# The order of work inside a step of the second attention, and the place of its first queries and keys

## What was changed

On TensorE the queries and keys of group 0 come before the last `down0`, and the queries of each later group at the end of the step before, ahead of the second product with the values. The values come right after the energies, the second energies later. ScalarE and VectorE follow: queries and keys are treated first; `add_attention1` comes behind the first `elu_plus_one`; all of `collect0` comes behind `state1`; parts of the routing move to other places in the step.

```diff
 # TensorE
             for n in range(NTILES + 1):
                 ...
                 next_layer(n)
+                if n == NTILES:
+                    q_of(0)
+                    k_of(0)
                 if n >= 1:
                     down0(n - 1)
             def q_of(g):
                 if g >= 1:
                     pe.wait_ge(v1_ready, g)
-                pe.wait_ge(xT_ready, NG + columns_before(1, g + LEAD))
-                pe.wait_ge(logits_here, NG + GPS)
+                else:
+                    pe.wait_ge(hid_ready, 2 * (NTILES - 1))
+                twice = len(COLUMNS[1].get(g + LEAD - 1, ())) > 1
+                pe.wait_ge(xT_ready, NG + columns_before(1, g + LEAD - (0 if twice or g == 0 else 1)))
+                if g == 0:
+                    pe.wait_ge(logits_here, NG + GPS)
                 pe.matmul(bank[0], w_attn1[:, 0:C], ...)
 # TensorE, a step
-                if new:
-                    q_of(g)
+                if new and g >= 1:
                     k_of(g)
                 if old:
                     energies(e, 0)
+                if new:
+                    v_of(g)
                 if has_sums(1, step):
                     ...
-                if new:
-                    v_of(g)
+                if old:
+                    energies(e, 1)
                 if has_sums(1, step):
                     ...
-                if old:
-                    energies(e, 1)
                 if new:
                     u_of(g)
                 ...
                     output1(y)
+                if g + 1 < NG:
+                    q_of(g + 1)
                 if old:
                     gather(e, 1)
 # VectorE, a step
+                if new:
+                    elu_plus_one(q1_exp, g, 0, e1[0], q1[g % 2], q1_max)
                 if 0 <= x < NG:
                     add_attention1(x)
                 route(1, step, 3)
-                if new:
-                    elu_plus_one(q1_exp, g, 0, e1[0], q1[g % 2], q1_max)
                 if old:
                     mask_energies(e, 0)
+                if new:
+                    elu_plus_one(k1_exp, g, 1, e1[1], k1, k1_max)
                 route(1, step, 0)
-                for n in STATS[1].get(step, ()):
-                    collect0(n, 0)
-                if new:
-                    elu_plus_one(k1_exp, g, 1, e1[1], k1, k1_max)
                 ...
                     units1(g)
+                route(1, step, 1)
+                if new:
                     state1(g)
                 for n in STATS[1].get(step, ()):
+                    collect0(n, 0)
                     collect0(n, 1)
                     statistics(1, n)
                 ...
 # ScalarE: the last tile of the first experts, and a step
+                    minus_exp(q1_done, 0, 0, e1[0], q1_max, q1_exp)
+                    minus_exp(k1_done, 0, 1, e1[1], k1_max, k1_exp)
                     results0(n - 1)
 ...
-                if new:
+                if new and g >= 1:
                     minus_exp(q1_done, g, 0, e1[0], q1_max, q1_exp)
+                    minus_exp(k1_done, g, 1, e1[1], k1_max, k1_exp)
                 if last:
                     squares(y)
                 ...
                     copy_energies(e, 0)
+                if new:
+                    tanh1(v1_done, g, 0, th1[0], v1_ready, v1_tanh)
                 if has_sums(1, step):
                     keep_sums(...)
                 if new:
-                    minus_exp(k1_done, g, 1, e1[1], k1_max, k1_exp)
-                    tanh1(v1_done, g, 0, th1[0], v1_ready, v1_tanh)
+                    queries1(g)
+                if old and not masked_by_dve(e):
+                    copy_energies(e, 1)
                 if last:
                     totals(y)
                 ...
-                if old and not masked_by_dve(e):
-                    copy_energies(e, 1)
-                if new:
-                    queries1(g)
+                if new:
                     tanh1(u1_done, g, 1, th1[1], u1_ready, u1_tanh)
                     keys_by_token(g)
```

More of the change, by code:

```diff
@@ L927, in next_layer_read, with q_of, k_of @@
                     pe.wait_ge(ranks_read, NS + 1)
+            def q_of(g):
+                if g >= 1:
+                    pe.wait_ge(v1_ready, g)
+                else:
[4 more added lines that the diff above has]
+                    pe.wait_ge(logits_here, NG + GPS)
+                pe.matmul(bank[0], w_attn1[:, 0:C], flat(xTg(g)), start=True, stop=True).then_inc(q1_done, 1)
+            def k_of(g):
+                pe.wait_ge(xT_ready, NG + columns_before(1, g + LEAD))
+                if g >= 1:
+                    pe.wait_ge(u1_ready, g)
+                pe.matmul(bank[1], w_attn1[:, C:2 * C], flat(xTg(g)), start=True, stop=True).then_inc(k1_done, 1)
             pe.wait_ge(mix0_ready, NG)
@@ L938, in tensor_program @@
                 next_layer(n)
+                if n == NTILES:
+                    q_of(0)
+                    k_of(0)
                 if n >= 1:
                     down0(n - 1)
-            def q_of(g):
-                if g >= 1:
-                    pe.wait_ge(v1_ready, g)
-                pe.wait_ge(xT_ready, NG + columns_before(1, g + LEAD))
-                pe.wait_ge(logits_here, NG + GPS)
[L949 to L956, removed]
             def v_of(g):
@@ L988, in energies @@
                     pe.wait_ge(ranks_read, NS + 1)
+                    pe.wait_ge(out_ready, NTILES)
+                    pe.wait_ge(hid_ready, 2 * NTILES)
                 if i >= 1:
@@ L1030, in output1 @@
                 m.then_inc(y1_done, 1)
-            pe.wait_ge(out_ready, NTILES)
             pe.wait_ge(consts1_made, 1)
@@ L1593, in vector_program @@
                 route(1, step, 3)
-                if new:
-                    elu_plus_one(q1_exp, g, 0, e1[0], q1[g % 2], q1_max)
                 if old:
                     mask_energies(e, 0)
-                route(1, step, 0)
-                for n in STATS[1].get(step, ()):
-                    collect0(n, 0)
                 if new:
                     elu_plus_one(k1_exp, g, 1, e1[1], k1, k1_max)
+                route(1, step, 0)
                 for n in STATS[1].get(step - 1, ()):
@@ L1796, in scalar_program, with minus_exp @@
                         exponentials(0, s)
+            def minus_exp(done, g, b, e, ready, said):
+                act.wait_ge(done, g + 1)
+                if g >= 1:
+                    act.wait_ge(ready, g)
+                own(act.activation(e[:], bank[b], ACT.Relu, bias=bqk1neg[:, b:b + 1], scale=-1.0))
+                act.activation(e[:], e[:], ACT.Exp, scale=-1.0).then_inc(said, 1)
             def silu(n, c):
@@ L1848, in scalar_program @@
                     exponentials(1, 0)
[L1851 to L1856, removed]
             def queries1(g):
```

## The program it belongs to

```python
x = x + L0_attn(xn) + L0_ffn(xn)
xn = layernorm(x)
# L1_attn
q = elu(xn @ Wq.T + bq);  k = elu(xn @ Wk.T + bk)
v = silu(xn @ Wv.T + bv); u = silu(xn @ Wu.T + bu)
energy = einsum('bhnd,bhmd->bhnm', q, k) * tril(ones(n, n))
out = einsum('bhnm,bhmd->bhnd', energy, v)
x = x + (u * rms_norm(out, scale)) @ Wo.T + bo + L1_ffn(xn)   # 8 experts, top 2
```

## The kernel as it stood

| | |
|---|---|
| time, median of 3 runs | 942.94 us (939.75 to 944.49) |
| profiled execution, its own time | 942.12 us |
| its span | 940.6 us |
| mean granted clock of TensorE | 0.978 |
| busy: PE, DVE, ACT, POOL | 90%, 74%, 61%, 66% of the span |
| second attention | from 422.75 us (first queries) to about 675 us |

### Its profile

One profiled execution on the slowest core, in us unless ns is written; L12 is line 12 of the kernel. 1 busy time (PEld: TensorE's weight loads), 2 busy tenths in 40 slices (PEclk: granted clock), 3 DMA queues, 4 the chain that ended last, 5 costly groups with the idle time before them and its releaser, 6 DMA issues.

```text
span 940.6 us, 22382 instructions
## 1 busy us (share of the span) xinstructions
PE 844.7 (90%) x7975; PEld 754.7 (80%) x7975; DVE 698.1 (74%) x1809; ACT 574.1 (61%) x1185; POOL 623.7 (66%) x607
## 2 busy tenths in 40 slices
PE   3789999999699998986888888878899899999997
PEld 3678888889699998984665656656799899999997
DVE  7778787886377988985789897887664466667786
ACT  5756555454367677657777776663465466755662
POOL 4157767777105788775788887875777777656663
PEclk9999999999899999997999999998899899999999
DMA  9799991117459998851111111112866777789996
GB/s 270 228 408 398 397 380 61 51 51 250 148 161 283 304 307 265 261 181 37 40 39 38 39 39 40 39 42 59 324 210 204 246 264 265 259 299 320 359 362 201
DMA packets 130990, 191.06 MB, mean 203 GB/s; under 512 B 15808, under 2 KB 85952, under 8 KB 130752
## 3 DMA queue, kind: packets, MB, share of 16 engines
q1 hardware_dynamic: 96720, 141.21, 44.7%
q0 software_dynamic: 16640, 34.37, 11.0%
q10 hardware_dynamic: 17520, 14.06, 4.7%
HBM read 110.74 MB, written 80.97 MB: 204 GB/s over the span
## 4 chain that ended last, share of the span: by engine, by line
PE 52%; DVE 24%; issue 7%; ACT 6%; DMA 6%; POOL 5%; SPq 1%; DVEq 0%; POOLq 0%; ACTq 0%
PE pair L887 10%; PE pair L833 4%; PE pair L834 4%; PE pair L835 4%; PE pair L864 4%; PE pair L754 3%; PE pair L1021 2%; DVE X L1497 2%; PE pair L667 2%; DVE a_en L1564 2%; ACT a_rows L1662 2%; POOL ex_joined L1989 2%; DVE stats_t L1132 2%; DMA ex_stage<-in_experts 2%; PE pair L674 2%
## 5 line engine op out<-in xcount | busy, mean ns | idle before, releaser
L1978 POOL DMA_INDIRECT sent<-a_rows,slot x224 | 221.5, 989 | 87.4 <-issue 54.8
L1989 POOL DMA_INDIRECT ex_joined<-outs,slot x128 | 133.9, 1046 | 88.9 <-DMA outs<-ex_tile_out 50.9
L2080 POOL DMA_INDIRECT back<-ex_tile_out,address x136 | 147.5, 1085 | 63.1 <-issue 32.6
L833 PE MATMUL pair<-ex_x_hi,ex_w_hi 128*128 128x256 f32 x497 | 147.9, 298 | 0.0
L834 PE MATMUL pair<-ex_x_lo,ex_w_hi 128*128 128x256 f32 x497 | 141.6, 285 | 0.0
L835 PE MATMUL pair<-ex_x_hi,ex_w_lo 128*128 128x256 f32 x497 | 141.4, 285 | 0.0
L887 PE MATMUL pair<-ex_stage,ex_hid 128*128 128x128 f32 x1136 | 132.5, 275 | 0.0
L887 PEld LDWEIGHTS pair<-ex_stage,ex_hid 128*128 128x128 f32 x1136 | 129.9, 192 | 0.0
L1697 ACT ACTIVATE ex_w_hi<-ex_stage 128x768 fp32r<-128x768 f32 (+1 forms) x72 | 67.5, 937 | 90.7 <-DMA ex_stage<-in_experts 90.7
L1335 DVE TENSOR_TENSOR ex_w_lo<-ex_stage,ex_w_hi 128x768 fp32r<-128x768 f32 (+1 forms) x72 | 77.4, 1075 | 40.4 <-ACT ex_w_hi L1697 39.9
L1816 ACT ACTIVATE ex_hid<-pair,ex_stage 128x256 f32<-128x256 f32 x284 | 107.1, 498 | 0.1
(11 more groups left out here) (247 smaller groups left out, 1994.0 us busy)
## 6 DMA issues: line engine op xcount, KB each, us to landing
ex_stage<-in_experts SPq DMA_DIRECT2D x72, 578.0 KB, 5.3
outs<-v_heads SPq DMA_DIRECT2D x8, 4352.0 KB
ex_stage<-in_experts SPq DMA_DIRECT2D x72, 320.0 KB, 4.7
ex_tile_in<-sent SPq DMA_DIRECT2D x72, 128.0 KB
outs<-ex_tile_out SPq DMA_DIRECT2D x71, 128.0 KB
ex_joined<-back ACTq DMA_DIRECT2D x15, 512.0 KB, 8.3
ex_tile_in<-sent SPq DMA_DIRECT2D x54, 132.0 KB
X<-in_x SPq DMA_DIRECT2D x16, 256.0 KB, 5.1
```

The source lines that it names most:

```text
L833: pe.matmul(o[:, of_half], wh, x_hi[i % 2][:, of_half], start=True, stop=False)
L1978: pool.indirect_dma_start(out=sent[layer], out_offset=bass.IndirectOffsetOnAxis(ap=slot_i[layer][k][:, s, j:j + 1], axis=0), in_=rows[laye ...
L1989: pool.indirect_dma_start(out=joined[g % NJOIN][:, j, k, :], out_offset=None, in_=outs, in_offset=bass.IndirectOffsetOnAxis(ap=slot_i[0][k ...
L2080: pool.indirect_dma_start(out=back, out_offset=bass.IndirectOffsetOnAxis(ap=address[i % NSIDE][:, s // HALF, s % HALF:s % HALF + 1], axis= ...
```

## Measured

The kernel needs nearly the same time, 0.47% less.

The kernel with the change took 937.53 us, median of 8 runs (934.87 to 939.52), against 942.67 us before (8 runs of the same comparison). The ratio is 0.9953, 95% interval 0.9936 to 0.9969: about 4.4 us faster, 3 to 6 us. The profiled execution took 937.29 us, its span is 935.8 us.

What follows compares the result with a forecast made beforehand. No single engine was full; a chain of waits through VectorE, ScalarE and TensorE was taken to bound the second attention. Gains 2.4 + 1 + 2 + 3 + 3 = 11.4 us, less a third, gave 8 us: 935 us, range 926 to 942.

Steps and rivals of the forecast that it cites:

- The start: Start of the second attention: first queries issued before the last down product take about 2.4 us off, perhaps 1 more in two steps.
- VectorE's wait of 1.0 us a step for the state goes: Within a step: keys, values and units come 2 to 3 us earlier, so VectorE's idle time ahead of the state's product goes.
- GpSimd then holds the step: Once VectorE's idle time goes, GpSimd limits the step: its transfers wait for TensorE only about 3.4 us in five steps.
- where a step also has statistics I expect only 0.3 us: 6 steps, 2 us: Second attention's steps with statistics: GpSimd holds the step, so only 0.3 us is gained in each of 6, 2 us.
- Steps without statistics: Steps 5 and 11 to 14: both engines have more room, about 0.6 us gained in each, 3 us.
- The late steps: Last four steps: the long routing stands in the chain and costs less when moved behind the keys, 3 us.
- the gain reaches the end: Second experts after the attention: they follow and keep TensorE nearly full, so the gain should reach the kernel's end.
- The deduction of a third for new waits: Whole sum: a third taken off the 11.4 us for new waits, leaving 8 us.
- A gain over 0.5%: Whole kernel: faster by over 0.5% had chance 0.72, within 0.5% 0.20, slower 0.08.
- The strongest way to the other side: Joining both halves between state and gated product adds 1.25 us in 8 steps; 953 us if the state's product comes no earlier.

## Review

### Why the prediction was nearly right in its time and wrong in the middle of the stage

The change made the kernel 0.47% faster (942.67 to 937.53 us, ratio 0.9953 with an interval of 0.9936 to 0.9969). The main cause is a gain at the start and a gain in the new order of the steps, part of which the middle of the stage gives back. Issuing the first queries and keys ahead of the last down product is worth 3.2 us: with that part alone the kernel took 940.42 us, ratio 0.9966. The new order within a step, without that start, took 939.14 us, ratio 0.9955, 4.2 us faster. What the start adds to the new order is not shown by the times (ratio 0.9953 with it, 0.9955 without); in the traces the first queries reach VectorE 2.7 us earlier with it. In the new order steps 4 to 6 and 11 to 14 take 3.2 and 2.1 us less, and steps 7 to 10 take 3.9 us more. In step 7 GpSimd comes late with its masks and one of them holds up VectorE; in steps 8 and 9 TensorE waits for VectorE in one piece, and its clock falls behind that wait, about 1.3 us each time.

- The start. I forecast 2.4 us, and 1 more in the first two steps, 3.4 together. The part alone measured 3.2 us, between 1.8 and 4.6. In the trace the first queries reached VectorE 3.7 us earlier (422.84 instead of 426.57), but 1.0 us of it was there before the change acts, so 2.7 us are the start's: the 2.4 us were right within 0.3. The 1 us more is not seen: the gated product (`a_uo`, VectorE's product of the attention's output with the units, once a step) of step 3 came 2.7 us earlier, 1.7 us without that head start.
- The claim that VectorE's wait of 1.0 us a step for the state goes, since keys, values and units come earlier. Wrong: over 73 us, nearly all in steps with statistics, this wait was 5.0 us before and 5.4 us after. The idle time stayed in the first part of the step, where VectorE now also waited for the second energies and longer for the units' tanh, and the joining was put into the other part, behind the state, where VectorE has no gap.
- The claim that GpSimd then holds the step. Right for steps 4 to 7, and stronger than I said. In the trace GpSimd waited for another engine once between 451 and 508 us. In steps 8 and 9 it waited 2.5 us for VectorE's variance and had room. With half of VectorE's joining left out, steps 4 to 10 took 96.6 us, 13.8 us each, with GpSimd waiting once; with its masks also cut to an eighth they took 92.4 us and the kernel went from 935.94 to 925.04 us (ratios 0.9938 and 0.9805). The cut masks also no longer hold up VectorE's joining products, and the two effects were not separated.
- The step of the prediction that failed: "where a step also has statistics I expect only 0.3 us: 6 steps, 2 us". Measured in the trace, these six steps changed by -1.2, -0.5, +1.3, +1.7, +1.4 and -0.6 us, together 2.2 us longer. Two things stood in its place. The early steps ran faster than GpSimd can feed (13.8, 12.7 and 13.8 us), so in step 7 a mask started 2.7 us after its energies were there, against 1.3 us before, and the other mask ran beside a joining product on VectorE, which took 1.23 us instead of 0.35; with short masks step 7 fell from 16.0 to 15.1 us. And in steps 8 and 9 TensorE waited 3.1 and 2.1 us for the queries, because VectorE had the whole joining, the statistics and a part of the routing ahead of the gated product. Before, TensorE waited as long in all, but twice in a step, for the queries and for the keys, never over 1.5 us (4.2 and 4.1 us in five steps, now 8.5 us and nothing). Behind the long waits the granted clock fell to half. The same step with the same matmuls took 14.7 us at full clock and 16.0 us with the fall. At 1.3 us each the two falls are 2.6 us, more than the 2.2 us by which the six steps grew; the sum of the prediction had no term for them.
- Steps without statistics: 3 us forecast for steps 5 and 11 to 14; measured 1.5 + 2.1 = 3.6 us. Right in size, and the 2.1 us came again with the new order alone (53.6 us in steps 11 to 14, 55.6 before).
- The late steps: 3 us forecast, 1.0 us measured in steps 15 to 18. The two executions' falls of the clock lie in different steps there, and in the change step 15 grew from 15.2 to 17.3 us: a long part of the routing now stands between units and state, and TensorE waited 2.8 us for the masked state `a_kv`. Whether this term was right is not shown: with the start alone, so in the old order, the same steps took 53.7 us, and with the new order alone 54.4 us, so the executions differ by more than the term.
- That the gain reaches the end: right, 271.0 and 271.3 us from the last `a_uo` to the end.
- The deduction of a third for new waits. The plain sum was 11.4 us, the prediction 8 us, the measured gain 4.4 to 5.1 us (by ratio and by medians). What was lost took more than half of the sum; the third had no source but a guess. A gain over 0.5% was held the likeliest, and the measured one lies just under it.
- The strongest way to the other side, that joining both halves behind the state costs 1.25 us in each of 8 steps: it did act, but in part. With the first half put back ahead of the values, steps 8 to 10 went from 46.4 to 42.1 us in the trace, some 2.6 us of it because no fall of the clock lay there, and yet the kernel took 938.29 us, ratio 0.9943, no clear difference from the change.

What stays open: how much of the loss in step 7 is GpSimd's late queue and how much the mask that holds up VectorE. And putting VectorE's work elsewhere in a step gave no clear gain in three tries (routing ahead of the first mask 939.96 us, joining ahead of the values 938.29 us, routing ahead of the state 936.07 us), though two of them made steps 7 to 10 shorter in the trace. TensorE's clock fell in some other step in those executions; whether it evens out the gain in every execution was not tried.

### What to carry to other kernels

When the steps of a software pipeline are brought forward on three engines, look at the fourth: add up its work per step together with its fixed gaps, for here a busy share of 84% (47.9 of 57 us) was a full queue. By the Trainium skill, "Perfetto Trace Analysis", section "Identifying the Most-Contended Engine", the engine to work on is the one with the highest busy share, which for TensorE is not the share of its matmuls. Among VectorE, ScalarE and GpSimd that would have been VectorE here (48.8 of 57 us from 451 to 508 us, GpSimd 47.9); the measurement says both, in turn. Look also at how a wait is cut up: two short waits became one long one, and in this stretch the clock fell only behind long ones. Split the stage into its steps before and after by one instruction that comes once a step: the sum over the stage hides that in this trace 3.2 us were won in three steps and 3.9 lost in the next four.

### What the runs showed of the hardware that had not been expected

- An indirect transfer issued from GpSimd costs its row plus a gap: 0.97 us busy and about 0.3 us ahead of the next transfer, in which nothing was awaited (24 and 8 gaps in 57 us, 8.4 us together).
- A fall of TensorE's granted clock to half (0.50) does not follow from the wait alone. A wait of 1.65 us for the keys was followed by no fall in the kernel before (at 578 us) and by one with the start alone (at 576 us). A wait of 3.2 us in step 16 was followed by a fall in the kernel before and by none with the start alone, and that step took 19.0 and 16.3 us. In the change waits of 3.1 and 2.1 us were followed by one and a wait of 1.8 us was not; with half of the joining put back a wait of 2.1 us was not. The falls lasted 3 to 7 us.
- A joining product on VectorE (128x128, 0.34 us at the least) that started while GpSimd masked energies ended only after the mask: it took 1.23 us, from 500.57 to 501.80, beside a mask from 500.54 to 501.64. The 56 such products from 440 to 556 us took 21.7 us before, 17.6 us in the change, and 16.6 us with the routing moved ahead of the state, where none met a mask.
- The mask on GpSimd took 1.10 us for 1,024 columns and 0.30 us for 128.
